# A graph network kernel: edge attributes compacted by matrix products in place of indirect gathers, and the steps of a round in a new order

## The diff under test

The compacting product now gives the attributes themselves. Each round's attributes are loaded in order; VectorE and ScalarE split every float32 value into three bf16 parts, and ScalarE adds six bf16 facts, so that a chunk has 126 columns (`parts`). For each chunk one product with a one-hot of 128 places adds into a window of a 512-column bank, whose start is fixed per chunk (`BANDS`); two products with zeros open and close the bank. The result has features on partitions, so the transposes and the gathers are gone, and W1 is applied as three bf16 products. The facts come back by four small products. The one-hot has half the elements and two buffers, and lies with the new tiles in the space of `win`. The edge ids are dropped. All pieces of a round move to other values of k, and LEAD goes from 3 to 4. A count of kept edges replaces the check on `most`.

```diff
-ROOM = 2 * P
+ROOM = P
+SPAN = 4 * P
 PAIRS = BATCHES // 2
+KEPT = 0.2003
+BANDS = [max(round(KEPT * P * (k + 0.5)) - P // 2, 0) for k in range(BATCH)]
+BANDS += [SPAN // 2 + first for first in BANDS]
...
+WIDE = 3 * R + 6
...
-LEAD = 3
+LEAD = 4
...
+            sizes = [2 * 2 * BATCH * R, 2 * BATCH * R, 2 * BATCH * WIDE, 2 * BATCH * ROOM]
+            firsts = [sum(sizes[:k]) for k in range(5)]
+            hot = spare[:, firsts[3]:firsts[4]].bitcast(BF).rearrange("p (n a e k) -> p n a e k", n=2, a=BATCH, k=2)
+            raw = spare[:, 0:firsts[1]].rearrange("p (n c r) -> p n c r", n=2, r=R)
+            raw_up = spare[:, 0:firsts[1]].bitcast(BF).rearrange("p (n c r x) -> p n c r x", n=2, r=R, x=2)[:, :, :, :, 1]
+            rest_e = spare[:, firsts[1]:firsts[2]].rearrange("p (c r) -> p c r", r=R)
+            rest_up = spare[:, firsts[1]:firsts[2]].bitcast(BF).rearrange("p (c r x) -> p c r x", r=R, x=2)[:, :, :, 1]
+            parts = spare[:, firsts[2]:firsts[3]].bitcast(BF).rearrange("p (n c r) -> p n c r", n=2, r=WIDE)
...
+                def attr_of(q, b):
+                    sp.dma_start(raw[:, b].rearrange("p c r -> p (c r)"), attr_r[at(q)].rearrange("o p e -> p (o e)")).then_inc(f_raw[b], 16)
+
                 def point(i, b, k):
-                    if k == 3 and inside(i, 4) and (not isinstance(i, int) or i + 4 > 1):
-                        sp.wait_ge(f_feat, i + 3)
-                        dst_rows_of(i + 4, b)
+                    if k == 2 and inside(i, 3) and (not isinstance(i, int) or i + 3 > 1):
+                        sp.wait_ge(f_feat, i + 2)
+                        dst_rows_of(i + 3, 1 - b)
+                    if k == 3 and inside(i, 6) and (not isinstance(i, int) or i + 6 > 1):
+                        sp.wait_ge(f_fa, i + 5)
+                        sp.sem_inc(s_mark, 1)
+                        attr_of(i + 6, b)
...
-                def gather(b, c):
-                    pool.indirect_dma_start(ag[:, b, c, :], None, attr,
-                                            bass.IndirectOffsetOnAxis(ap=kept[:, b, c:c + 1], axis=0)).then_inc(f_gath[b], 16)
-
                 def point(i, b, k):
-                    if k == 3 and inside(i, 0):
+                    if k == 1 and inside(i, 0):
                         pool.wait_ge(f_m1, i + 1)
...
-                    if k == 3 and inside(i, 3):
-                        pool.wait_ge(f_ids, i + 4)
-                        if not (isinstance(i, int) and i < -1):
-                            pool.wait_ge(f_at, i + 2)
-                        pool.sem_inc(s_mark, 1)
-                        for c in range(2):
-                            gather(1 - b, c)
...
-                    if k == 0 and inside(i, 1):
-                        act.wait_ge(f_at, i + 2)
-                        if not (isinstance(i, int) and i < 0):
-                            act.wait_ge(f_h, i + 1)
-                        nc.scalar.activation(attr_sb[:].rearrange("r (c e) -> r c e", c=4), ps_at[0:R], ACT.Copy).then_inc(f_atc, 1)
...
+                    if k == 1 and inside(i, 4):
+                        act.wait_ge(f_rest, i + 5)
+                        if not (isinstance(i, int) and i < -2):
+                            act.wait_ge(f_move, i + 3)
+                        nc.scalar.activation(parts[:, b, :, 0:R], raw_up[:, b], ACT.Copy)
+                        nc.scalar.activation(parts[:, b, :, R:2 * R], rest_up, ACT.Copy)
+                        nc.scalar.activation(parts[:, b, :, 3 * R:WIDE], facts[:, at((i + 4) * (2 * BATCH), 2 * BATCH), :], ACT.Copy).then_inc(f_fa, 1)
+                    if k == 2 and inside(i, 3):
+                        act.wait_ge(f_move, i + 4)
+                        if not (isinstance(i, int) and i < -1):
+                            act.wait_ge(f_h, i + 2)
+                        nc.scalar.activation(chosen[:, 1 - b, :], bank_a[0:WIDE, :], ACT.Copy).then_inc(f_ev, 1)
+                    if k == 3 and inside(i, 2):
+                        act.wait_ge(f_h, i + 3)
+                        if not (isinstance(i, int) and i < -1):
+                            act.wait_ge(f_gate, i + 2)
+                        nc.scalar.activation(hid[0:H, :], ps_h[0:H, :], ACT.Silu, bias=b1s[:]).then_inc(f_hid, 1)
...
-                def move(q):
-                    for c in range(4):
-                        for i in range(BATCH):
-                            k = (c // 2) * BATCH + i
-                            last = nc.tensor.matmul(ps_moved[:, c, :], hot[:, k // 2, (c % 2) * P:(c % 2 + 1) * P, k % 2],
-                                                    facts[:, at(q * (2 * BATCH) + k), :].rearrange("p a k -> p (a k)"),
-                                                    start=(i == 0), stop=(i == BATCH - 1))
-                    last.then_inc(f_move, 1)
+                def move(b):
+                    here = hot[:, b]
+                    nc.tensor.matmul(bank_a[0:WIDE, :], zero_b[:, 0:WIDE], zero_b[:, 0:1].to_broadcast([P, SPAN]), start=True, stop=False)
+                    for k in range(2 * BATCH):
+                        nc.tensor.matmul(bank_a[0:WIDE, BANDS[k]:BANDS[k] + ROOM], parts[:, b, k, :], here[:, k // 2, :, k % 2], start=False, stop=False)
+                    nc.tensor.matmul(bank_a[0:WIDE, :], zero_b[:, 0:WIDE], zero_b[:, 0:1].to_broadcast([P, SPAN]), start=False, stop=True).then_inc(f_move, 1)
 
...
                 def point(i, b, k):
-                    if k == 0:
+                    if k == 0 and inside(i, 3):
+                        pe.wait_ge(f_hot, i + 4)
+                        pe.wait_ge(f_fa, i + 4)
+                        pe.wait_ge(f_low, i + 4)
+                        if not (isinstance(i, int) and i < -2):
+                            pe.wait_ge(f_ev, i + 3)
+                        move(1 - b)
+                    if k == 1:
                         if inside(i, 2):
-                            pe.wait_ge(f_ids, i + 3)
+                            pe.wait_ge(f_ev, i + 3)
+                            if not (isinstance(i, int) and i < 0):
+                                pe.wait_ge(f_run, i + 1)
+                            if not (isinstance(i, int) and i < -1):
+                                pe.wait_ge(f_ids, i + 2)
+                            for c in range(4):
+                                last = nc.tensor.matmul(ps_fact[:, c, :], chosen[:, b, c * P:(c + 1) * P], ident_b[0:WIDE, 3 * R:WIDE], start=True, stop=True)
+                            last.then_inc(f_fact, 1)
                             if not (isinstance(i, int) and i < -1):
                                 pe.wait_ge(f_hott, i + 2)
-                            for c in range(4):
-                                last = nc.tensor.matmul(ps_across[:, c, :], moved[:, b, c, 2:3].to_broadcast([P, P]), ident16[:],
-                                                        start=True, stop=True)
-                            last.then_inc(f_acr, 1)
+                            nc.tensor.matmul(bank_c[:], ident_b[0:WIDE, 3 * R + 1:3 * R + 2].to_broadcast([WIDE, P]), chosen[:, b, :],
+                                             start=True, stop=True).then_inc(f_acr, 1)
                         if inside(i, 1):
-                            pe.wait_ge(f_gath[1 - b], every(i + 1, 1 - b, 64))
+                            pe.wait_ge(f_ids, i + 2)
+                            ranks(1 - b)
+                            pe.wait_ge(f_hott, i + 2)
+                            pe.wait_ge(f_win[1 - b], every(i + 1, 1 - b, 16))
                             if not (isinstance(i, int) and i < 0):
-                                pe.wait_ge(f_hid, i + 1)
-                            pe.sem_inc(s_mark, 1)
-                            for c in range(4):
-                                last = nc.tensor.transpose(ps_at[0:R, c, :], ag[:, 1 - b, c, :], ident[:])
-                            last.then_inc(f_at, 1)
-                        if inside(i, 0):
-                            pe.wait_ge(f_hid, i + 1)
-                            if inside(i, 2):
-                                pe.wait_ge(f_m16, i + 3)
-                            elif i >= 1:
-                                pe.wait_ge(f_m1, i)
+                                pe.wait_ge(f_ej, i + 1)
+                            features(1 - b)
+                            pe.wait_ge(f_hid, i + 2)
                             pe.sem_inc(s_mark, 1)
                             for c in range(4):
                                 last = nc.tensor.matmul(ps_gate[:, c, :], hid[:, c * P:(c + 1) * P], w2s[:], start=True, stop=True)
                             last.then_inc(f_gate, 1)
-                    if k == 1 and inside(i, 3):
-                        pe.wait_ge(f_hot, i + 4)
-                        if not (isinstance(i, int) and i < -2):
-                            pe.wait_ge(f_m16, i + 3)
-                        if not (isinstance(i, int) and i < 1):
-                            pe.wait_ge(f_m1, i)
```

(141 more changed lines are left out.)

136 lines of the change are left out of this document (67 added, 69 removed).

## What the kernel has to compute

```python
gate = silu(edge_attr @ W1.T + b1) @ W2.T + b2       # [E, 48]
ei = emb[atom_z[src]]; ej = emb[atom_z[dst]]         # [E, 32]
gate = gate + sum(ei * (ej @ adaptW.T), -1)
cw = where(distances < 6.0, 0.5 * (cos(pi * distances / 6.0) + 1.0), 0.0)
mj = node_mult[dst]
msg = gate * h[dst] * (cw * mj)[:, None]
agg = segment_sum(msg, src); tot = segment_sum(mj, src)
x = x + layernorm(h + agg / clip(tot, 1e-8), gamma, beta)
# second layer: deg from the edges, then 5 times
h = 0.2 * segment_sum(w * h[row], col) + 0.8 * x
```

## Where the time went without the edit

| | |
|---|---|
| time, median of 3 | 2611.59 us |
| profiled execution | 2611.02 us, span 2609.3 us |
| TensorE matmul / weight load busy | 2071.4 us (79%) / 1727.2 us (66%) |
| VectorE / ScalarE / GpSimd busy | 1547.0 (59%) / 709.0 (27%) / 1138.4 us (44%) |
| mean granted clock of TensorE | 0.724 |
| the stage of rounds | about 250 to 1620 us of the span |
| hardware queue / software queue | 312.84 MB / 45.27 MB |

### Profiler output for the unedited kernel

The page is one execution under the profiler, slowest core; times in us unless marked ns, Lnnn a source line. Parts: engine busy times, 40 slices in busy tenths (PEclk is TensorE's granted clock), DMA queues, the critical chain, the costliest instruction groups (busy, mean ns, idle before and its releaser), DMA issues. The chain is left out here.

```text
span 2609.3 us, 80300 instructions
## 1 busy us (share of the span) xinstructions
PE 2071.4 (79%) x31661; PEld 1727.2 (66%) x31661; DVE 1547.0 (59%) x3058; ACT 709.0 (27%) x1662; POOL 1138.4 (44%) x923
## 2 busy tenths in 40 slices
PE   1302699899999898989898999666662799999997
PEld 1300477676767676667676776555652799999996
DVE  4627876666666676767666776687878322222223
ACT  0204233333333333333333334333332100000000
POOL 3770277777777777877777777100000000000000
PEclk9999956555555565655656555576665899999998
DMA  7981021122121121122112221333230899999996
GB/s 231 364 170 29 9 58 58 58 58 58 58 58 57 56 59 58 58 58 59 57 57 59 58 59 58 109 109 101 85 109 34 329 361 346 341 373 347 373 348 221
DMA packets 149120, 361.96 MB, mean 139 GB/s; under 512 B 68521, under 2 KB 76553, under 8 KB 148601
## 3 DMA queue, kind: packets, MB, share of 16 engines
q1 hardware_dynamic: 119072, 312.84, 34.4%
q0 software_dynamic: 29776, 45.27, 6.8%
HBM read 255.83 MB, written 102.19 MB: 137 GB/s over the span
## 5 line engine op out<-in xcount | busy, mean ns | idle before, releaser
L825 POOL DMA_INDIRECT by_tile<-outrow,sidx x404 | 511.1, 1265 | 215.1 <-issue 120.4
L1490 PE MATMUL ps_u<-u_hl,ring 128*128 128x96 f16 (+1 forms) x12005 | 538.4, 208 | 71.2 <-DVEq L1551 57.3
L829 POOL DMA_INDIRECT ag<-in_attr,kept x404 | 494.9, 1225 | 212.4 <-DVE kept L1139 90.2
L1490 PEld LDWEIGHTS ps_u<-u_hl,ring 128*128 128x128 fp8e4 x12005 | 537.8, 98 | 71.8 <-issue 71.8
L874 ACT ACTIVATE full<-counts 128x392 fp8e4<-128x392 f32 x800 | 354.2, 495 | 720.0 <-PE counts L934 710.1
L934 PEld LDWEIGHTS counts<-hot_tile,hot_low 64*128 64x128 f16 x6400 | 273.9, 112 | 243.5 <-issue 120.6
L934 PE MATMUL counts<-hot_tile,hot_low 64*128 64x49 f16 x6400 | 318.6, 209 | 134.3 <-DVE hot_mult L1086 90.2
L940 PE MATMUL ps_tot<-hot_mult,hot_low 128*128 128x98 f16 x3200 | 277.1, 266 | 9.1 <-issue 9.1
L940 PEld LDWEIGHTS ps_tot<-hot_mult,hot_low 128*128 128x128 f16 x3200 | 235.1, 131 | 22.3 <-issue 10.2
L1083 DVE TENSOR_TENSOR hot_low<-cols,e_low 128x2048 f16<-128x2048 f16 x200 | 243.6, 1218 | 0.0
L1094 DVE TENSOR_TENSOR hot<-cols,place 128x4096 f16<-128x4096 f16 x101 | 230.7, 2284 | 0.0
(11 more groups left out here) (273 smaller groups left out, 2465.9 us busy)
## 6 DMA issues: line engine op xcount, KB each, us to landing
ring<-counts_d SPq DMA_DIRECT2D x245, 784.0 KB, 5.9
counts_d<-full SPq DMA_DIRECT2D x50, 784.0 KB
by_tile<-zrows SPq DMA_DIRECT2D x14, 1848.0 KB, 19.4
win<-by_tile SPq DMA_DIRECT2D x98, 264.0 KB, 2.9
ag<-in_attr,kept POOLq DMA_INDIRECT x404
by_tile<-outrow,sidx POOLq DMA_INDIRECT x404
dwin<-by_dst SPq DMA_DIRECT2D x101, 60.0 KB
by_dst<-drow SPq DMA_DIRECT2D x1, 2940.0 KB, 23.5
```

The source lines that it names most:

```text
L825: pool.indirect_dma_start(by_tile[c // 2][:, :], bass.IndirectOffsetOnAxis(ap=sidx[:, b, c:c + 1], axis=0), outrow[:, b, c, :], None).then ...
L829: pool.indirect_dma_start(ag[:, b, c, :], None, attr, bass.IndirectOffsetOnAxis(ap=kept[:, b, c:c + 1], axis=0)).then_inc(f_gath[b], 16)
L1490: last = nc.tensor.matmul(ps_u[k][:, j - j0, 0:wide], ring[:, j, t * P:(t + 1) * P], u_hl[:, it % 2, t, 0:wide], start=(t == 0), stop=(t = ...
```

## A guess before measuring

The prediction took TensorE to bound the rounds. Cheaper products (35 us) and half of TensorE's idle time (50 us) made 85 us less, with a few more for the clock: 2520 us, range 2430 to 2600.

## Measured

The edit saved 7.8% of the run time.

The kernel after takes 2410.11 us (median of 4 runs, 2406.72 to 2411.98), beside 2611.23 us for the kernel before on the same chip: a ratio of 0.9224, 95% interval 0.9208 to 0.9239, 201 us less. The forecast was 2520 us with a range down to 2430.

A forecast was written before the change was run, and what follows sets the result against it.

The forecast's parts named there:

- a part of 50 us: In the rounds: no gathers, half of GpSimd's issues and the looser order together save 50 us in all.
- that TensorE set the pace: In the rewritten stretch TensorE is the limit, busy 234 of 250 us at a granted clock of 0.6.
- The saving in products: TensorE's products per round: 5.2 us go, 4.6 to 5.1 come, saving 10 to 60 us in all, 35 in the middle.
- an overlap that was assumed: Most of TensorE's new products should overlap well, so they cost 4.6 to 5.1 us a round.
- the forecast's two prices: TensorE products of 128 and 512 columns: 0.11 and 0.44 us by 98-column products, 0.14 and 0.57 by spreading products.
- Half of TensorE's idle time goes: TensorE idles 62 us in 800, 1 us a round; half of it goes, 50 us in all.
- VectorE and ScalarE stay off the limit: In the rounds VectorE gets about 0.3 us more a round, ScalarE under 2 us; both keep free time.
- The higher clock: A denser TensorE may get the upper clock level a little more often, saving a few us more.
- The feared slow side: VectorE's long step and ScalarE's copies delay count-product evictions, net 0.5 us a round: 2660 us; chance of slower 0.09.

## Review

### Why the prediction was wrong

The forecast was faster, which came true, but 2520 us with a range of 2430 to 2600, and the kernel took 2410.11 us: 201 us less, where 92 were forecast.

**The main cause is the new order of the pieces, which the forecast valued at a part of 50 us.** In the new kernel, with every instruction kept, making the one-hot at the end of the long k = 3 piece, one piece ahead of its products as in the old kernel instead of three, cost 154 us (2564.05 us). With that and TensorE's products moved to one piece ahead of VectorE's work on them instead of two, the kernel took 2677.06 us, 267 us more, and more than the kernel before; that distance is two or three pieces in the old kernel, so this second run shows what order can cost and isn't the old order. How much of the 201 us the order gives alone can't be read as one number. Nor is it shown that the distance as such is what counts: in the first run VectorE's wait for TensorE's ranks grew from 1.2 to 2.6 us a round, by about the 1.2 us of the one-hot, while TensorE's own wait in front of the compacting products stayed at 17.5 us in 800 (18.8 with the one-hot three pieces ahead). So the one-hot may simply have filled a wait of VectorE's.

The gathers are the second part: taken from the old kernel alone they gave 37 us (2577.1 us), put back into the new one they cost 110 us (2519.85 us). The 110 us hold up to 44 us in 800 of GpSimd's waits for its own gathers, and the new order leaves the stores five pieces to land where the old one leaves eight, so they aren't the gathers' share of the 201. And one longer distance in the old kernel isn't enough: the one-hot made earlier there, with two buffers and without gathers, gave nothing (2574.37 us). VectorE's 126.0 us of waits for the compacting products came back as waits for the features and the stores.

**The step that failed first: that TensorE set the pace.** The forecast read it from 234 of 250 us busy at a granted clock of 0.6 and priced every microsecond of TensorE as a microsecond of the round. Four more 512-column products in each round of the old kernel, 1.9 us of TensorE time, left it at 60 rounds in 800 us; the clock went from 0.59 to 0.70 and the kernel from about 2615 to 2626.15 us. Less work did little too: with bf16 products in place of the float32 transposes and the float32 W1 product, 0.8 us a round less, 27 us came in place of some 85, and the clock fell to 0.55. Busy time at the lower level of the clock held slack that a share of 92% hides. How TensorE would bind at a clock held at 0.59 no run shows.

In its place the runs show, for the new kernel, VectorE and TensorE standing for each other (VectorE 84.1 us in 800 for the products of `ranks`, TensorE 112.0 us for `hot_mult`, the last part of VectorE's counting work), and a round that grows by 1.6 us when one instruction of VectorE moves. That the same held in the old kernel is argued from its waits: VectorE waited 98.0 us in 800 for the compacting products, up to 9.2 us at a time, 45.7 for the products that spread the target and 52.2 for the stores. These stood in the trace and were not weighed. Which of them came first in a round no run isolates.

**The saving in products, 0.1 to 0.6 us a round, did not come as such.** The new products take 3.94 us a round at a clock of 0.83, the old ones took 5.2 us at 0.59, which is 3.3 and 3.1 us at the full clock. TensorE's busy time times its clock is 7.4 us a round after and 7.3 before. The range also rested on an overlap that was assumed: at the dearer of the forecast's two prices, 0.14 and 0.57 us a product, the new products alone come to 5.7 us, more than the 5.2 taken off.

**"Half of TensorE's idle time goes" was the wrong quantity.** It grew, from 62 us in 800 (the forecast's sum) to 155 (800 less 644.92), while the rounds became faster. The idle time that shrank per round was VectorE's, from 4.3 us (259.1/60) to 1.9 us (137.0/72).

**That VectorE and ScalarE stay off the limit** held for their busy time: VectorE 9.0 to 9.2 us a round, each float32 subtraction 0.82 us where 0.7 was taken, and ScalarE 4.9 to 6.2 us. But VectorE, now 83% busy, is the busiest engine; TensorE waits 112.0 us in 800 for its `hot_mult`.

**The higher clock** was named as worth a few us more, from a denser TensorE. TensorE became less dense and the clock rose to 0.83. The rounds don't follow the clock: the old kernel did 62, 60 and 60 in 800 us at 0.55 (with less work on TensorE), 0.59 and 0.70 (with more), and the new one with added bf16 products did 68 at 0.90, fewer than 72 at 0.83. In each of these the work changed with the clock, so none gives the clock's own share. Why the chip grants more to the new kernel, and how much a granted clock of 0.6 would have cost there, stays open.

The feared slow side, evictions of the counts held up by longer work on VectorE and ScalarE, cost TensorE 18.0 us in 800 for ScalarE's copies and didn't decide.

### What to carry to other kernels

A TensorE that is 92% busy at a granted clock of 0.59 isn't shown to be the limit: put more products in, and see whether the time moves, before pricing what fewer would save. Where engines work off pieces in a fixed order, look for the longest waits of the engine that isn't busy, count how many pieces lie between producer and consumer, in both directions, and see what work could fill the wait. Lengthening one distance can only move the wait to the next, as it did in the old kernel. A load on a side engine, like the gathers here, measured 37 us in one kernel and 110 us in the other, so it has to be priced in the kernel as it will be.

### What the runs showed of the hardware

The granted clock didn't follow the profile's busy share of TensorE. In the old kernel it stayed at the lower level through stretches in which TensorE had no idle time (columns: stretch and its length in us; busy us and instructions of matmul, weight load, VectorE, ScalarE and GpSimd; granted clock; DMA share; GB/s):

```profile
640.00:644.00 4.00, 4.00 (x50) 2.81 (x49) 3.81 (x9) 1.84 (x5) 1.78 (x2) 0.50 0.14 31
644.00:648.00 4.00, 4.00 (x27) 2.62 (x27) 3.60 (x8) 1.12 (x3) 2.10 (x2) 0.50 0.12 27
648.00:652.00 4.00, 4.00 (x47) 3.79 (x48) 2.63 (x5) 1.33 (x3) 3.38 (x3) 0.50 0.16 35
```

In the new kernel it was at the upper level in a stretch with TensorE busy four fifths of the time:

```profile
604.00:608.00 4.00, 3.70 (x63) 3.17 (x62) 4.00 (x13) 3.15 (x9) 1.17 (x2) 1.00 0.00 0
608.00:612.00 4.00, 2.04 (x39) 1.24 (x36) 4.00 (x8) 2.87 (x9) 2.88 (x3) 1.00 0.29 113
612.00:616.00 4.00, 3.80 (x72) 3.21 (x69) 3.97 (x6) 2.80 (x7) 1.15 (x1) 1.00 0.93 361
```

The Trainium skill, page "TensorE: Matmul & The Clock Gate", Part 1, says that the throttled state is the default and that activity releases it. By these rows the profile's busy time isn't a measure of that activity.

Part 4 of the same page of the Trainium skill says that transposes on TensorE don't count as busy in the same way and that the full clock doesn't engage for them. By that rule one would look for a higher clock in the old kernel without them; with bf16 products in place of the float32 transposes and the float32 W1 product it was granted 0.55 where 0.59 stood. TensorE's busy time fell by 0.8 us a round with it, so the run doesn't test the rule alone, and in the new kernel the same float32 work went with 0.86 where bf16 products of the same 1.8 us a round went with 0.90, which is the way of the rule. Transposes alone don't explain the old kernel's low clock.
